# Key-masked attention layers: small inputs loaded one layer earlier, mask row as a 128-row product, value projections moved, unread products in waits

### What is the reference?

```python
"layer 2: hidden_states (4,256,256), audio_kv (4,512,256), 16 heads of 16"
a = _layer_norm(audio_kv, ln_gamma, ln_beta)
Q = (hidden_states @ Wq.T).reshape(B, Tt, HEADS, HEAD_DIM).transpose(0, 2, 1, 3)
K = (a @ Wk.T).reshape(B, Ta, HEADS, HEAD_DIM).transpose(0, 2, 1, 3)
V = (a @ Wv.T).reshape(B, Ta, HEADS, HEAD_DIM).transpose(0, 2, 1, 3)
scores = jnp.where(mask, jnp.einsum('bhtd,bhsd->bhts', Q, K) * scale, -inf)
out = jnp.einsum('bhts,bhsd->bhtd', softmax(scores), V)
return hidden_states + jnp.tanh(gate) * (out.reshape(B, Tt, D) @ Wo.T)
"layer 3: keys are x (the context, 512, masked) and latents (the stream, 256, unmasked)"
q = latents @ q_w + q_b; kv = concatenate([x, latents]) @ kv_w + kv_b
out = rmsnorm(softmax(where(full_mask, q k / DH, -inf)) v @ out_w + out_b + latents, postnorm_w)
return gelu(out @ mlp_w1 + mlp_b1) @ mlp_w2 + mlp_b2 + latents
```

### Which lines change?

The small inputs of layers 2 and 3 get tiles that live from the start of layer 1, and layer 1's SP issues them between its own small transfers; one semaphore of each layer counts all of them. The mask row and its selector become full tiles of 128 partitions, zero but for partition 0, cleared once. In layer 2 the value jobs are moved behind x and behind q, in layer 3 one value job is moved behind q and one to the end. Unread products (128x512 each) are put at the end of layer 0 (14), at the start of the last MLP (14), before the first layer's products of both MLPs (6), and before the two waits at the ends of layers 1, 2 and 3 (5 and 4 each). Left out of the diff below: semaphore names, the waits for single loads that are gone, and the call sites.

```diff
@@ -616,6 +616,7 @@
                 for x in last_mixes(a):
                     mix(x)
                 learned_out(a)
+            idle_products(pe, sh, sh.one(0), 14)
 
         @block.scalar
         def _(act):
...
@@ -1035,11 +1036,13 @@
         @block.tensor
         def _(pe):
             if tokens is not None:
+                idle_products(pe, sh, sh.one(3), 14)
                 pe.wait_ge(normed, NT)
             for k in range(KD):
                 for t in range(NT):
                     last = pe.transpose(turned_bank[:, k * W + t * P:k * W + (t + 1) * P], xn[:, t, k * P:(k + 1) * P], sh.ident[:])
             last.then_inc(turned, 1)
+            idle_products(pe, sh, sh.one(3), 6)
             pe.wait_ge(h_split, KD)
             for f in range(FT):
                 if f >= 4:
...
@@ -1284,6 +1287,9 @@
             load_stacks(1)
             for G in range(1, NG):
                 load_shift(G)
+                if G < 6:
+                    small2.load(sp, G - 1)
+                    small3.load(sp, G - 1)
 
         @block.gpsimd
         def _(pool):
...
@@ -1444,12 +1450,14 @@
                 if G - 3 >= 0:
                     back(G - 3)
 
+            idle_products(pe, sh, sh.one(0), 5)
             pe.wait_ge(back_used, NG)
             for k in range(KD):
                 bank_free(pe, ("turn", k))
                 for t in range(QT):
                     last = pe.transpose(t_bank(("turn", k))[:, t * P:(t + 1) * P], attn[:, t, k * P:(k + 1) * P], sh.ident[:])
                 last.then_inc(turn_done, 1)
+            idle_products(pe, sh, sh.one(0), 4)
             pe.wait_ge(attn_ready, KD)
             bank_free(pe, ("out", 0))
             at = slice(D + 2 * KF, 2 * D + 2 * KF)
...
@@ -1600,12 +1608,12 @@
         keys = lambda G, *pieces: [("sk", G, x) for x in pieces]
         score = lambda n: ("score", n // self.steps, n % self.steps)
         if own_keys:
-            fill = [[ctx(1)], [own(1)], [("sq", 1), ("v", 0)], keys(2, 0, 1), keys(2, 2) + keys(3, 0), keys(3, 1, 2)]
-            self.jobs = [("x",), ctx(0), ("v", 1), own(0), ("q",), ("sq", 0)] + keys(0, 0, 1, 2) + keys(1, 0, 1, 2)
-            after = [("v", 2)]
+            fill = [[ctx(1)], [own(1)], [("sq", 1)], keys(2, 0, 1), keys(2, 2) + keys(3, 0), keys(3, 1, 2)]
+            self.jobs = [("x",), ctx(0), own(0), ("q",), ("v", 0), ("sq", 0)] + keys(0, 0, 1, 2) + keys(1, 0, 1, 2)
+            after = [("v", 1), ("v", 2)]
         else:
             fill = [keys(2, 0), keys(2, 1), keys(3, 0), keys(3, 1), [("sq", 2)], [("sq", 3)], [], []]
-            self.jobs = [ctx(0), ctx(1)] + keys(0, 0, 1) + [("v", 0), ("v", 1), ("x",)] + keys(1, 0, 1) + [("q",), ("sq", 0), ("sq", 1)]
+            self.jobs = [ctx(0), ctx(1)] + keys(0, 0, 1) + [("x",), ("v", 0)] + keys(1, 0, 1) + [("q",), ("v", 1), ("sq", 0), ("sq", 1)]
             after = []
         for n in range(2 * self.steps):
             self.jobs.append(score(n))
...
@@ -1629,24 +1637,47 @@
 NG = 4
 
 
+class KeyInputs:
+
+
+    def __init__(self, nc, ctx, semaphore, name, mask, cols, rows, gate=None, norm=None):
+        sb = lambda n, s, d=FP32: ctx.enter_context(nc.sbuf_tensor(name + n, s, d))
+        self.mask_raw, self.cols, self.rows = sb("mask_raw", [1, S], mask.dtype), sb("cols", [P, 4]), sb("rows", [P, 2 * D])
+        self.gate = sb("gate", [P, 1])
+        self.norm_rows = None if norm is None else sb("norm_rows", [P, 2 * D])
+        self.gated = gate is not None
+        self.sources = [(self.mask_raw, mask), (self.cols, cols), (self.rows, rows.partition_broadcast(P))]
+        if gate is not None:
+            self.sources.append((self.gate, gate.partition_broadcast(P)))
+        if norm is not None:
+            self.sources.append((self.norm_rows, norm.partition_broadcast(P)))
+        self.loaded, self.total = semaphore("loaded", name + "in"), 16 * len(self.sources)
+
+    def load(self, sp, n):
+        if n < len(self.sources):
+            tile, dram = self.sources[n]
+            sp.dma_start(tile[:], dram).then_inc(self.loaded, 16)
+
+
 class Selectors:
 
 
     def __init__(self, nc, ctx, semaphore):
         sb = lambda n, s, d=FP32: ctx.enter_context(nc.sbuf_tensor("sel" + n, s, d))
         self.copies = sb("copies", [P, 4, 4, P], FP32R)
-        self.mask_column = sb("mask_column", [1, P], FP32R)
+        self.mask_column, self.mask_row = sb("mask_column", [P, P], FP32R), sb("mask_row", [P, S], FP32R)
         self.ones_k, self.ones_q = sb("ones_k", [P, 1]), sb("ones_q", [P, 1])
         self.blank, self.ready, self.columns = (semaphore(n, "sel") for n in ("blank", "ready", "columns"))
 
     def clear(self, pool):
         pool.memset(self.copies[:].bitcast(FP32), 0.0).then_inc(self.blank, 1)
         pool.memset(self.mask_column[:].bitcast(FP32), 0.0).then_inc(self.blank, 1)
+        pool.memset(self.mask_row[:].bitcast(FP32), 0.0).then_inc(self.ready, 1)
 
     def build(self, pool, ident, kind):
         if kind == 0:
             pool.wait_ge(self.blank, 2)
-            pool.memset(self.mask_column[:, ROWS_S - 1:P:64].bitcast(FP32), 1.0).then_inc(self.ready, 1)
+            pool.memset(self.mask_column[0:1, ROWS_S - 1:P:64].bitcast(FP32), 1.0).then_inc(self.ready, 1)
         for r in ((0, 2), (1,), (0, 1), (2,))[kind]:
             for h8 in range(2):
                 to = self.copies[:, kind, 2 * h8:2 * h8 + 2, :].rearrange("p v (half r d) -> p v half r d", half=2, r=4)[:, :, :, r, :]
...
@@ -1659,11 +1690,12 @@
         dve.tensor_reduce(self.ones_q[:], halves[:, :, ROWS_S - 1:ROWS_S], AX.XY, ALU.add).then_inc(self.columns, 1)
 
 
-def key_masked_attention(nc, sh, sel, L, k_src, ready, cols_dram, rows_dram, mask_dram, gate_dram, dest, next_weights, norm_dram=None):
+def key_masked_attention(nc, sh, sel, L, k_src, ready, small, dest, next_weights):
 
     SK, KT, KU, SU, STEPS, NS, LQT, LQ = L.SK, L.KT, L.KU, L.SU, L.steps, L.NS, L.QT, L.Q
     src_hi, src_lo = k_src
-    gated = gate_dram is not None
+    gated, with_norm = small.gated, small.norm_rows is not None
...
@@ -1753,13 +1779,6 @@
 
         @block.sync
         def _(sp):
-            sp.dma_start(mask_raw[:], mask_dram).then_inc(mask_loaded, 16)
-            if norm_dram is not None:
-                sp.dma_start(norm_rows[:], norm_dram.partition_broadcast(P)).then_inc(norm_loaded, 16)
-            sp.dma_start(cols[:], cols_dram).then_inc(cols_loaded, 16)
-            sp.dma_start(rows[:], rows_dram.partition_broadcast(P)).then_inc(small_loaded, 16)
-            if gated:
-                sp.dma_start(gate[:], gate_dram.partition_broadcast(P)).then_inc(small_loaded, 16)
             for G in range(NG):
                 if G == 1:
                     next_weights.load(sp)
...
@@ -1923,7 +1942,7 @@
                     last = pe.transpose(back_bank[:, qt * P:(qt + 1) * P], av_sb[:, qt * P:(qt + 1) * P], sh.ident[:])
                 last.then_inc(back_done, 1)
 
-            pe.wait_ge(sel.ready, 13)
...
@@ -2016,14 +2035,14 @@
                 act.wait_ge(shift_high, G + 1)
                 act.activation(shift_full[:], shift_bank, ACT.Copy).then_inc(shift_copied, 1)
 
-            if norm_dram is not None:
+            if with_norm:
                 act.wait_ge(var_ready, 1)
                 act.activation(root[:], var[:], ACT.Sqrt).then_inc(root_ready, 1)
             act.wait_ge(sel.columns, 2)
+            act.wait_ge(small.loaded, small.total)
             for x in L.jobs:
                 high(x)
             if gated:
-                act.wait_ge(small_loaded, NSM * 16)
                 act.activation(gate[:], gate[:], ACT.Tanh).then_inc(gate_ready, 1)
             for G in range(2, NG + 3):
                 for s in range(NS):
...
@@ -2113,15 +2128,16 @@
                     dve.wait_ge(norm_scaled, t + 1)
                     dve.scalar_tensor_tensor(sh.xs[:, t, :], sh.xs[:, t, :], rstd[:, t:t + 1], norm_rows[:, D:2 * D], ALU.mult, ALU.add).then_inc(x_ready, 1)
 
-            if norm_dram is not None:
+            dve.wait_ge(small.loaded, small.total)
+            dve.wait_ge(sel.ready, 14)
+            if with_norm:
                 norm_stream()
-            dve.wait_ge(mask_loaded, 16)
-            dve.tensor_scalar(mask_row[:], mask_raw[:], 0.0, -MASKED, ALU.is_equal, ALU.mult).then_inc(mask_ready, 1)
+            dve.tensor_scalar(mask_row[0:1, :], mask_raw[:], 0.0, -MASKED, ALU.is_equal, ALU.mult).then_inc(mask_ready, 1)
             if not gated:
                 dve.memset(gate[:], 1.0).then_inc(gate_ready, 1)
             for n, x in enumerate(L.jobs):
                 low(x)
-                if n == 0 and norm_dram is not None:
```

More of the change, by code:

```diff
@@ L1191, in low, with masked_attention @@
             dve.tensor_tensor(self.mask_parts[:, n + 1, :], whole, upper_half(whole), ALU.subtract).then_inc(self.mask_split, 1)
-def masked_attention(nc, sh, sel, early, context_norm, next_weights):
+def masked_attention(nc, sh, sel, small2, small3, early, context_norm, next_weights):
```

(31 more changed lines are left out.)

### What did one profiled run look like?

The page is one execution under the profiler, slowest core; times in us unless marked ns, Lnnn a source line. Parts: engine busy times, 40 slices in busy tenths (PEclk is TensorE's granted clock), DMA queues, the critical chain, the costliest instruction groups (busy, mean ns, idle before and its releaser), DMA issues. The chain is left out here.

```text
span 596.6 us, 10996 instructions; the slowest of 8 cores (579.2 to 596.6 us)
## 1 busy us (share of the span) xinstructions
PE 509.9 (85%) x3766; PEld 398.2 (67%) x3766; DVE 383.5 (64%) x1036; ACT 319.8 (54%) x711; POOL 222.1 (37%) x307
## 2 busy tenths in 40 slices
PE   2889999999877799999974879999678996799936
PEld 2767999899766699989863854444454543666626
DVE  3588997779966887867843758883343462334525
ACT  2355656566635767657743346777323376233843
POOL 2174765565511865646850043321200023200430
PEclk9598999999999999999988899999866579759967
DMA  7910022222110021050002254000000100004000
GB/s 225 319 61 36 2 94 102 72 72 71 55 53 1 31 76 39 17 188 1 1 2 76 86 155 104 3 3 4 13 23 0 71 3 3 19 0 142 3 10 10
DMA packets 15595, 33.47 MB, mean 56 GB/s; under 512 B 2578, under 2 KB 7539, under 8 KB 15028
## 3 DMA queue, kind: packets, MB, share of 16 engines
q1 hardware_dynamic: 15540, 32.77, 17.0%
HBM read 29.76 MB, written 0.13 MB: 50 GB/s over the span
## 5 line engine op out<-in xcount | busy, mean ns | idle before, releaser
L417 POOL TENSOR_TENSOR probs<-probs,denom 128x512 f32<-128x512 f32 x64 | 66.8, 1043 | 76.4 <-DVE denom L794 76.1
L410 POOL TENSOR_TENSOR w_lo<-lent,w_hi 128x512 fp32r<-128x512 f32 x32 | 41.3, 1291 | 38.6 <-ACT w_hi L346 22.6
L783 DVE CUSTOM_DVE_ANT_0 junk<-bank,zeros,lk_logit 128x512 bf16<-128x512 f32 x64 | 47.6, 746 | 8.7 <-PE bank L35 4.2
L1525 DVE CUSTOM_DVE_ANT_0 l1masked<-bank,l1mask 128x512 f32<-128x512 f32 x64 | 41.3, 688 | 11.4 <-PE bank L1355 6.7
L667 ACT ACTIVATE probs<-bank,neg_max 128x512 f32<-128x512 f32 x64 | 43.9, 686 | 7.9 <-DVE neg_max L783 7.9
L564 PE MATMUL bank<-ident,probs 128*128 128x128 f32 x256 | 39.2, 276 | 10.2 <-POOL probs L417 10.2
L800 DVE TENSOR_TENSOR pt_lo<-bank,pt_hi 128x512 fp32r<-128x512 f32 x64 | 43.6, 681 | 6.7 <-ACT pt_hi L678 6.6
L678 ACT ACTIVATE pt_hi<-bank 128x512 fp32r<-128x512 f32 x64 | 38.1, 595 | 15.9 <-PE bank L564 15.9
L1470 ACT ACTIVATE l1pt<-bank 128x512 f32<-128x512 f32 x64 | 34.7, 595 | 15.4 <-PE bank L1386 14.8
L564 PEld LDWEIGHTS bank<-ident,probs 128*128 128x128 f32 x256 | 29.8, 141 | 17.8 <-POOL probs L417 13.8
L33 PE MATMUL bank<-pt_hi,v_hi 128*128 128x256 f32 x128 | 38.8, 303 | 0.0
(11 more groups left out here) (418 smaller groups left out, 1614.0 us busy)
## 6 DMA issues: line engine op xcount, KB each, us to landing
lent<-in_kv_dram SPq DMA_DIRECT2D x16, 512.0 KB, 3.4
fcraw<-in_wq_dram SPq DMA_DIRECT2D x10, 256.0 KB, 5.2
lent<-in_lk_dram SPq DMA_DIRECT2D x2, 1024.0 KB, 9.2
wo_raw<-in_wo_dram SPq DMA_DIRECT2D x1, 2048.0 KB, 21.1
wo_raw<-in_wo_dram SPq DMA_DIRECT2D x8, 256.0 KB, 3.6
fcraw<-in_fc_dram SPq DMA_DIRECT2D x2, 1024.0 KB, 7.0
fcraw<-in_l_w_dram SPq DMA_DIRECT2D x2, 1024.0 KB, 4.9
fcraw<-in_mlp_dram SPq DMA_DIRECT2D x2, 1024.0 KB, 6.7
```

The costliest lines, as they stand in the source:

```text
L410: pool.tensor_tensor(w_lo[:, p % 2, at:at + 2], raw, w_hi[:, p % 2, at:at + 2].bitcast(FP32), ALU.subtract).then_inc(w_split, 1)
L417: pool.tensor_tensor(probs[:, g % RING, :], probs[:, g % RING, :], denom[:, at].broadcast_to([P, S]), ALU.mult)\
L783: dve.tensor_tensor_reduce(out=junk[:, g % 2, :], in0=s_bank(g), in1=zeros[:].broadcast_to([P, S]), scale=-SC0, scalar=lk_logit[:, qt, h:h ...
L1525: dve.tensor_tensor_reduce(out=masked[:, n % 2:n % 2 + 1, :], in0=s_bank(n).rearrange("p (c k) -> p c k", c=1), in1=mask[:, qt:qt + 1, :], ...
```

### How fast was the old version?

| | before |
|---|---|
| time, median of 3 runs (lowest to highest) | 602.48 us (601.27 to 628.11) |
| profiled execution | 598.4 us, span of its slowest core (core 6) 596.6 us |
| spans of the 8 cores | 595.0, 588.8, 579.2, 588.6, 586.9, 591.9, 596.6, 586.8 us |
| mean granted TensorE clock of core 2 and core 6 | 0.939 and 0.902 |
| busy on core 6 | PE 85%, DVE 64%, ACT 54%, POOL 37% |
| layer 2, first product to last | 430.1 to 508.9 us |
| layer 3, first product to last | 510.9 to 576.8 us |
| last MLP, first product to last | 581.3 to 592.8 us |

### What did the forecast say?

TensorE was taken as the bound in layers 2 and 3, hardly ever idle and often at half clock. Safe part (waits, mask products) 9, clock 10, MLPs and ends 4, overrun 2: 602.5 - 9 - 10 - 4 + 2 = 581 us, range 568 to 593 us.

### Did it help?

The edit saved 4.8% of the run time.

| | before | after |
|---|---|---|
| time, median (lowest to highest), 4 runs each | 601.88 us (595.62 to 628.11) | 570.70 us (568.42 to 573.00) |
| ratio of after to before, 95% interval | | 0.9515 (0.9429 to 0.9601) |
| profiled execution, slowest core | 596.6 us (core 6) | 568.8 us (core 0) |

The account below looks back on a forecast made before the run.

Parts of the forecast that it names:

- the clock's drops follow the waits: Layers 2 and 3: TensorE's drops to half clock were said to follow its waits for inputs; no separate size.
- Waits for loads: Layer 2's first selector product waits 3.1 us for k's low part; with inputs there early about 2 us go.
- Waits for q's low part: Before the query selectors of layers 2 and 3: a value job behind q fills 1.9 and 1.5 us, about 3 us.
- One-row mask products: 16 mask products, each about 0.3 us dearer than a full product of the same width: some 4 us gained.
- Clock: Layers 2 and 3 keep full clock in half of core 6's 32 us at half clock: about 10 us gained.
- the 32 us at half clock: Core 6's two busy windows in layers 2 and 3, 452 to 470 us at 0.50 and 520 to 534 us at 0.52.
- The limit named for the steps: Layers 2 and 3 at full clock: VectorE and ScalarE limit the steps, so only a third of 32 us counted.
- MLPs and the ends of the layers: The two MLP stages and the layers' ends were to give perhaps 4 us more.
- Unread products that run past their wait: The 14 ahead of the last MLP, at half clock, take twice as long and overrun: about 2 us lost.
- The way to the slower side: Unread products delay six stage ends, layers 2 and 3 stay slow: 9 us gain, 13 us delay, 606 us; slower 0.04.

### Why was the prediction right in its range and off in its parts?

The prediction was 581 us with a range of 568 to 593 us, and a faster kernel; 570.7 us was measured, a gain of 29 to 31 us where 21 us had been summed up. The main cause of the outcome is the clock of TensorE in layer 2. From its first selector product to its first turned scores layer 2 needs 23.4 us instead of 37.3 us (medians of the 8 cores), the same products at a granted clock of 1.00 instead of 0.50 to 0.70 on the slowest core. These 13.9 us are half of the 26.5 us by which the part of the program from the end of layer 0 to the last product became shorter (270.8 to 244.3 us).

What held the clock down on most cores was two things together. Behind a wait of 1.93 us of TensorE for q's low part it fell, and with one-row mask products among the products behind it the clock stayed low longer. With both put back into the changed kernel layer 2 took 34.7 us, the clock being down for 20.8 us on one core; with only the wait put back 30.2 us (14.0 us down); with only the one-row products put back 25.0 us, at full clock on seven of eight cores. In layer 3, behind a wait of 0.9 us for the maxima, the clock was at half for 3.4 us on six of eight cores with the products over 128 rows, and for 13.7 us on six with one-row products. The full product alone, put into the kernel before, took 27.4 us in layer 2 and 0.9816 of the time (0.9773 to 0.9859); part of that is a shorter wait for k's low part there. Of the 13.9 us, 2.6 us stayed gained with both put back; the small inputs loaded late again cost 0.8 us in the same stretch, and no run accounts for the rest.

The prediction let the clock's drops follow the waits. A wait makes a drop likely, not certain. All eight cores of the kernel before have the wait of 1.93 us, and core 2 kept its full clock through the scores behind it; so did one core of eight with the wait put back. The wait of 0.9 us in layer 3 was followed by no drop on any core when the value jobs were back in their old places. What decides it in a single core is not shown.

What about the one-row product prolongs the low clock is not shown either. It uses one row of the array, and it also adds a pause around itself; no run separated the two.

Point by point:

- Waits for loads, 2 us expected. Right: layer 2's first selector product comes 2.3 us earlier, and with the loads put back late it was 2.2 us later again.
- Waits for q's low part, 3 us expected in both layers. Right in layer 2, where 1.9 us became 0.5 us. In layer 3 the 1.5 us went, but moving the value job opened a wait of 0.84 to 1.53 us for x's low part, which the prediction did not have.
- One-row mask products, 0.3 us each, 4 us expected. As a cost of the product itself this is near: 0.2 us each in layer 2 at full clock (25.0 against 23.4 us for eight). But this is the step that failed: the prediction counted the product only by its duration, and its larger effect was on how long the clock stays down.
- Clock, 10 us expected, by half of the 32 us at half clock in layers 2 and 3. Mis-sized and misplaced. Half of 32 us at half clock gives back 8 us at full clock, not 10 us; and the 32 us were two windows only, while layer 2 alone had about 33 us at half clock on core 6 up to its first turned scores (16.8 us at 0.70 and 23.0 us at 0.50). Layer 2 gave about 11 us alone, an estimate (13.9 us less 1.6 us of mask product and 1.2 us of wait). Layer 3 gave nearly none: 38.8 to 35.4 us up to its first turned scores, which is about the size of its wait and its mask products; its front ran at 0.67 on the core with the longest span. That the range held is in part luck, as layer 2's larger share stood in for layer 3's.
- Why the changed kernel loses layer 3's clock on most cores is not settled. With late loads or without the unread products it took 30.6 us there. Some of these cores had lost the clock before, in layer 2's pipeline behind its first turned scores, as had core 7 of the changed kernel (32.9 us there instead of 26.3 us, and then 30.6 us in layer 3), but not all. With the value jobs in their old places it took 31.6 us. The new wait for x's low part is a candidate that no run tested alone; four cores of the run with late loads have it and keep the full clock.
- The limit named for the steps was right: a step of scores in layer 2 starts every 1.35 us after the change, with two maxima of about 0.69 us each on VectorE.
- MLPs and the ends of the layers, 4 us expected. Too small: 3.3 us in the first MLP, 1.2 us at each end of layers 1 and 2, 1.2 us in the last MLP, about 7 us. The front of layer 1, behind the first MLP, took 1.0 us more (13.8 to 14.8 us); without the unread products it took 15.2 us, so they are not the cause, which stays open.
- Unread products that run past their wait, 2 us of loss expected. It was 1.0 us, from layer 3's last transposes to the last MLP's first (7.5 to 8.5 us), where the granted clock was about 0.79 on six of the eight cores; on the two cores at full clock the same stretch took 7.0 us.
- The way to the slower side, delays at the stage ends with a clock that stays down, did not occur: without the unread products the kernel took 0.967 of the time before (0.9569 to 0.9771), with them 0.9515 (0.9429 to 0.9601).
- The slowest core gained more than the middle, 27.8 against 24.6 us: spans lay between 579.2 and 596.6 us before and between 559.8 and 568.8 us after, as the cores differed mostly by their clock.

The new places of the value jobs brought no net time that shows here. With the jobs put back in their old order the ratio to before is 0.9514 (0.9376 to 0.9653), as with the whole change: layer 2 loses 6.8 us and layer 3 gets 3.8 us back. The interval is too wide to see a difference of 3 us.

### What carries over to other kernels?

Where cores that run the same program differ by several per cent, compare their granted clock in the same stretch before anything else: the fastest core shows what the others can reach. Here core 2 had 1.00 where core 6 had 0.50, and after the change all eight have 1.00 in layer 2 up to its first turned scores. When a job is moved to fill one wait, look for the wait that it filled before. A short wait of TensorE can cost more than its length when half-clock work follows it, so look for the trigger and for what keeps the clock low as two things, and undo them together as well as one by one. Unread products pay in the waits where they stand; they did nothing for layer 2's scores, and at half clock they can run past the wait.

### What had not been expected of the hardware

- Dense work is not enough for the clock to return soon: with one-row products among the others TensorE was busy for 19.90 of 20.8 us at 0.51 in layer 2, and for all of 12.70 us at 0.52 in layer 3. With products over 128 rows in their place the stretches on the cores shown were 14.0 and 3.9 us, and TensorE was busy for all of both.
- The clock can fall behind a wait or inside it. With the value jobs in their old places TensorE resumed on core 3 at full clock at 437.29 us, and the clock fell to half at about 439 us. In the kernel before, on core 6, it fell 2 us into the wait of 3.1 us for k's low part:

```profile
core 6: us, PE busy (x), PEclk, DMA share, GB/s
433.10:435.10 2.00, 0.01 (x1) 1.00 0.47 114
435.10:436.20 1.10, 0.00 (x0) 0.50 0.19 56
```
